# Causal attention: mask, norm factor and row maximum in one VectorE operation, and a reordered top-2 prologue

## What was changed

The query table `cosw`/`sinw` is built with `-SCALE`, so the scores come out negated. One `tensor_tensor_reduce` on VectorE computes `out = (scores + above) * r` into SBUF and the minimum of `out` into `minus_highest`. The exponential reads that SBUF copy with scale -1 and that minimum as its bias. The mask matmul and ScalarE's product for the bias go. The scores of unit u+2 wait for the VectorE operation of unit u, not for its exponential. `above` becomes a 128 x 512 fp32 table, and its bf16 copy and that of `ident` go. In the prologue, the combine weights, their transposes and the first `b2` product move ahead of the row lists; `place_weights` moves ahead of `row_tokens` and takes three small operations from `weights`; ScalarE's first two weight splits move behind the copies of the transposed combine weights.

```diff
-                if n == 0:
-                    act.wait_ge(s["r_ready"], g * 2 + 2)
-                act.wait_ge(s["negmax_done"], u + 1)
-                act.activation(bias[:, slot:slot + 1], negmax[:, slot:slot + 1], ACT.Copy,
-                               scale=r[:, b % 4, n % 2, n // 2:n // 2 + 1]).then_inc(s["bias_ready"], 1)
-                act.wait_ge(s["bias_ready"], u + 1)
+                act.wait_ge(s["highest_done"], u + 1)
...
-                act.activation(probs[:, slot, 0:keys], banks[slot][:, 0:keys], ACT.Exp,
-                               bias=bias[:, slot:slot + 1], scale=r[:, b % 4, n % 2, n // 2:n // 2 + 1],
+                act.activation(probs[:, slot, 0:keys], minus_scores[:, slot, 0:keys], ACT.Exp,
+                               bias=minus_highest[:, slot:slot + 1], scale=-1.0,
...
-                at_least(pe, s["exp_done"], u - 1)
+                at_least(pe, s["highest_done"], u - 1)
...
-                        both(kT, ALL, b % 2, slice(0, keys)), True, False, shared=True)
-                pe.matmul(out[:, keys - P:keys], ident16[:], above16[:], start=False, stop=True,
-                          skip_group_check=True).then_inc(s["scores_ready"], 1)
+                        both(kT, ALL, b % 2, slice(0, keys))).then_inc(s["scores_ready"], 1)
...
+                if n == 0:
+                    v.wait_ge(s["r_ready"], g * 2 + 2)
                 v.wait_ge(s["scores_ready"], u + 1)
-                at_least(v, s["bias_ready"], u - 1)
-                v.tensor_reduce(negmax[:, slot:slot + 1], banks[slot][:, 0:keys], AX_X, ALU.max,
-                                negate=True).then_inc(s["negmax_done"], 1)
+                at_least(v, s["exp_done"], u - 1)
+                v.tensor_tensor_reduce(minus_scores[:, slot, 0:keys], banks[slot][:, 0:keys],
+                                       weights.above[:, KEYS - keys:], r[:, b % 4, n % 2, n // 2:n // 2 + 1],
+                                       MASKED, ALU.add, ALU.min,
+                                       minus_highest[:, slot:slot + 1]).then_inc(s["highest_done"], 1)
...
-            split_w(0)
-            split_w(1)
             act.wait_ge(s["route_matmuls"], routed["combineT"])
             for half in range(2):
                 act.activation(logitsT[:, half], banks[6 + half][0:ED, :], ACT.Copy).then_inc(s["combineT_copied"], 1)
-            split_w(2)
-            split_w(3)
+            for q in range(4):
+                split_w(q)
...
+            pe.wait_ge(s["combine_ready"], 1)
+            for t in range(TILES):
+                ins = pe.transpose(banks[6 + t // HT][0:ED, t % HT * P:t % HT * P + P], combine[:, t, :], ident[:])
+            ins.then_inc(s["route_matmuls"], 1)
+            sum_b2(0)
             for u in range(PICKS):
...
-            pe.wait_ge(s["combine_ready"], 1)
-            for t in range(TILES):
-                ins = pe.transpose(banks[6 + t // HT][0:ED, t % HT * P:t % HT * P + P], combine[:, t, :], ident[:])
-            ins.then_inc(s["route_matmuls"], 1)
...
+            for i in range(1, 4):
+                sum_b2(i)
...
             weights()
+            combined()
             places()
-            combined()
+            place_weights()
             row_tokens()
-            place_weights()
+            add_b2(0)
             w_lo(0)
             w_lo(1)
             row_weights()
-            for i in range(4):
+            for i in range(1, 4):
                 add_b2(i)
```

More of the change, by code:

```diff
@@ L54 @@
 LN_EPS = 1e-5
-MASKED = -float(2 ** 100)
+MASKED = float(2 ** 100)
 class Count:
@@ L619, in _ @@
             unit(1, 1, True)
-            attention_weights.split_hi(act, ident)
+            attention_weights.split_hi(act)
             with act.Fori(0, PAIRS) as i:
@@ L781, with __init__ @@
 class AttentionWeights:
-    def __init__(self, sb, sb_till_split, sem, dram):
+    def __init__(self, sb, sem, dram):
         self.raw = sb("c_w_raw", [P, WQ + 2 * WK], F32)
@@ L790, in __init__ @@
         self.headnorm = sb("headnorm", [P, 2, HD], F32)
-        self.above16 = sb("above_bf16", [P, P], BF16)
-        self.ident16 = sb("ident_bf16", [P, P], BF16)
-        self.above = sb_till_split("above", [P, P], F32)
+        self.above = sb("above", [P, KEYS], F32)
         self.w_loaded, self.wo_loaded = sem("c_w_loaded"), sem("c_wo_loaded")
@@ L797, in __init__ @@
         self.w_hi, self.w_lo = sem("c_w_hi"), sem("c_w_lo")
-        self.constants_ready = sem("c_constants_ready")
         self.parts = [slice(part * WQ, part * WQ + WQ) for part in range(2)]
@@ L805, in __init__, with split_hi @@
                       (self.above[:], dram["above"], self.tables_loaded)]
[L807 to L810, removed]
+    def split_hi(self, act):
         act.wait_ge(self.w_loaded, 16)
@@ L856, in attention @@
         cos, sin, headnorm = weights.cos, weights.sin, weights.headnorm
-        above16, ident16 = weights.above16, weights.ident16
         cosw = [sb(f"cosw_{n}", [P, 2, HD], F32) for n in "qk"]
@@ L873, in attention @@
         V = pair("V", [P, 4, 2, 2, HD])
-        negmax = sb("negmax", [P, 2], F32)
-        bias = sb("exp_bias", [P, 2], F32)
+        minus_scores = sb("minus_scores", [P, 2, KEYS], F32)
+        minus_highest = sb("minus_highest", [P, 2], F32)
         total = sb("exp_total", [P, 2, UNITS], F32)
@@ L892, in attention @@
             means_done r_ready roped rope_added qk_ready
-            qk_turned qkT_hi qkT_lo v_hi v_lo scores_ready negmax_done bias_ready exp_done rtotal_done
+            qk_turned qkT_hi qkT_lo v_hi v_lo scores_ready highest_done exp_done rtotal_done
             p_turned pT_hi pT_lo pv_done oT_hi oT_lo out_done out_added"""
@@ L1190, in _ @@
             project(1, 1, 1, (2, 3), first_banks[1, 1])
-            pe.wait_ge(weights.constants_ready, 2)
             pe.wait_ge(s["copied"], 3)
@@ L1326, in _ @@
             H2 = HD // 2
-            for m, scale in ((0, SCALE), (1, 1.0)):
+            for m, scale in ((0, -SCALE), (1, 1.0)):
                 wide = headnorm[:, m:m + 1, :].to_broadcast([P, 2, HD])
@@ L1529, in top2_ffn @@
         routed = {n: i + 1 for i, n in enumerate("""logitsT_half0 logits_half0 logitsT_half1 logits_half1 counts
-            ranks row_tokens combineT row_weights b2_of_tiles0 b2_of_tiles2 b2_of_tiles4 b2_of_tiles6""".split())}
+            ranks combineT b2_of_tiles0 row_tokens row_weights b2_of_tiles2 b2_of_tiles4 b2_of_tiles6""".split())}
         own = Count(sem("d_vector_own"))
@@ L1716, in turn_logits, with sum_b2 @@
                 ins.then_inc(s["route_matmuls"], 1)
+            def sum_b2(i):
+                for t in (2 * i, 2 * i + 1):
+                    pe.wait_ge(s["combineT_copied"], t // HT + 1)
+                    ins = pe.matmul(banks[2 + i][:, t % 2 * D:t % 2 * D + D],
+                                    logitsT[:, t // HT, t % HT * P:t % HT * P + P], start.b2[:],
+                                    start=t % 2 == 0, stop=t % 2 == 1, skip_group_check=True)
+                ins.then_inc(s["route_matmuls"], 1)
             pe.wait_ge(s["gw_lo"], 1)
@@ L1837, in weights @@
                 own.settle(v)
[L1838 to L1841, removed]
             def places():
@@ L1897, in place_weights @@
             def place_weights():
+                own.tick(v.tensor_copy(weight_hi[:], weight[:]))
+                own.settle(v)
+                own.tick(v.tensor_copy(values[:, :, 0], f32(weight_hi[:])))
+                own.tick(v.tensor_tensor(values[:, :, 1], weight[:], f32(weight_hi[:]), ALU.subtract))
+                own.settle(v)
                 wide = [P, PICKS, 2, ROWS]
@@ L1987, in program @@
                 sb_part = lambda n, s, d: part.enter_context(nc.sbuf_tensor(n, s, d))
-                weights = AttentionWeights(sb, sb_part, sem, dram)
+                weights = AttentionWeights(sb, sem, dram)
                 routed = RoutedStart(sb_part, sem, dram, iota)
@@ L2038 @@
     lay["headnorm"] = np.stack([np.broadcast_to(a[f"L1_xattn_{n}_norm_w"], (P, HD)) for n in "qk"], 1)
-    lay["above"] = np.triu(np.full((P, P), MASKED, np.float32), 1)
+    lay["above"] = np.concatenate([np.zeros((P, KEYS - P)), np.triu(np.full((P, P), MASKED), 1)], 1).astype(np.float32)
     def of_pair(w1, w2, j):
```

## The computation

```python
q, k, k_ctx = rms_norm(q, q_norm_w), rms_norm(k, k_norm_w), rms_norm(k_ctx, k_norm_w)
q, k = q*cos + rotate_half(q)*sin, k*cos + rotate_half(k)*sin
k_full, v_full = concat([k_ctx, k]), concat([v_ctx, v])        # 256 + 256 keys
scores = einsum('blhd,bmhd->bhlm', q, k_full) * scale + mask   # causal over the last 256 keys
out = einsum('bhlm,bmhd->blhd', softmax(scores), v_full)
x = x + out.reshape(B, L, 16*128) @ wo
# then
weights, selected = top_k(softmax(layernorm(x) @ gate_w + gate_b), 2)   # renormalised
h = gelu(einsum('nd,edf->enf', layernorm(x), w1) + b1)
x = x + einsum('ne,end->nd', comb, einsum('enf,efd->end', h, w2) + b2)
```

## Where the time went without the edit

| | |
|---|---|
| median of 3 runs | 892.27 us |
| profiled execution, own time / span | 893.72 us / 891.9 us |
| TensorE matmul busy | 812.1 us, 91% |
| VectorE busy | 714.3 us, 80% |
| ScalarE busy | 499.6 us, 56% |
| GpSimd busy | 350.8 us, 39% |
| granted TensorE clock, mean | 0.955 |
| attention units | from about 266 us to about 665 us |
| top-2 prologue | from about 665 us to about 708 us |

### Its profile

One profiled execution on the slowest core, in us unless ns is written; L12 is line 12 of the kernel. 1 busy time (PEld: TensorE's weight loads), 2 busy tenths in 40 slices (PEclk: granted clock), 3 DMA queues, 4 the chain that ended last, 5 costly groups with the idle time before them and its releaser, 6 DMA issues. The chain is left out here.

```text
span 891.9 us, 15859 instructions
## 1 busy us (share of the span) xinstructions
PE 812.1 (91%) x5183; PEld 701.1 (79%) x5183; DVE 714.3 (80%) x1456; ACT 499.6 (56%) x1079; POOL 350.8 (39%) x404
## 2 busy tenths in 40 slices
PE   4898999999667999999999999999975899999995
PEld 3676788888555888888888888887753799999995
DVE  5775798887896898889888998898776488888882
ACT  2112433223136786778776777777623387777772
POOL 2101122122345665466554565554010344455423
PEclk9998999999889999999999999999985699999998
DMA  6001011110100010001000100000024678799832
GB/s 225 1 0 36 19 53 37 52 53 18 47 1 1 25 48 1 1 16 34 25 1 1 41 3 1 1 1 1 1 70 168 205 231 225 176 263 232 218 61 25
DMA packets 24248, 58.37 MB, mean 65 GB/s; under 512 B 5160, under 2 KB 11696, under 8 KB 23664
## 3 DMA queue, kind: packets, MB, share of 16 engines
q1 hardware_dynamic: 18128, 48.56, 17.0%
q0 software_dynamic: 5760, 7.87, 5.6%
q10 hardware_dynamic: 288, 1.05, 0.4%
HBM read 51.43 MB, written 6.03 MB: 64 GB/s over the span
## 5 line engine op out<-in xcount | busy, mean ns | idle before, releaser
L1042 ACT ACTIVATE PT_hi<-bank 128x384 fp32r<-128x384 f32 (+1 forms) x128 | 69.8, 545 | 85.2 <-PE bank L1147 85.1
L1034 ACT ACTIVATE probs<-bank,exp_bias,r 128x384 f32<-128x384 f32 (+1 forms) x128 | 92.9, 726 | 4.2
L1298 DVE TENSOR_REDUCE negmax<-bank 128x1 f32<-128x384 f32 (+1 forms) x128 | 78.8, 616 | 10.6 <-PE bank L1138 10.4
L1581 POOL DMA_INDIRECT out_x<-d_y_rows,d_scatter_index x30 | 50.8, 1693 | 90.8 <-DVE d_y_rows L1796 86.2
L1305 DVE TENSOR_TENSOR PT_lo<-bank,PT_hi 128x384 fp32r<-128x384 f32 (+1 forms) x128 | 78.9, 616 | 9.3 <-ACT PT_hi L1042 9.3
L1777 DVE TENSOR_TENSOR d_w_lo<-d_w_raw,d_w_hi 128x1024 fp32r<-128x1024 f32 x60 | 73.4, 1225 | 7.3 <-ACT d_w_hi L1610 6.7
L957 POOL TENSOR_TENSOR r<-means,c_minus_half 128x6 f32<-128x6 f32 x32 | 46.0, 1436 | 69.2 <-DVE means L1262 69.2
L88 PE MATMUL bank<-d_hT_of_slot_hi,d_w_lo 128*128 128x256 f32 x240 | 69.4, 289 | 2.7 <-DVE d_hT_of_slot_lo L1787 2.7
L948 POOL TENSOR_TENSOR squares<-q_rows 128x512 f32<-128x512 f32 x32 | 33.3, 1042 | 97.4 <-ACT kv_rows L999 96.5
L1147 PE MATMUL bank<-ident,probs 128*128 128x128 f32 x448 | 70.3, 274 | 0.8 <-DVE PT_lo L1305 0.8
L89 PE MATMUL bank<-d_hT_of_slot_lo,d_w_hi 128*128 128x256 f32 x240 | 68.3, 284 | 0.0
(11 more groups left out here) (269 smaller groups left out, 2800.4 us busy)
## 6 DMA issues: line engine op xcount, KB each, us to landing
d_w_raw<-in_wd SPq DMA_DIRECT2D x60, 512.0 KB, 5.1
b_w_raw<-in_wb SPq DMA_DIRECT2D x17, 384.0 KB, 3.1
c_w_raw<-in_wqkv SPq DMA_DIRECT2D x4, 1024.0 KB, 4.9
c_wo_raw<-in_wo SPq DMA_DIRECT2D x4, 512.0 KB, 3.7
ctxT_raw<-in_ctxT ACTq DMA_DIRECT2D x2, 512.0 KB, 6.9
x<-in_x SPq DMA_DIRECT2D x2, 512.0 KB, 7.2
h_rows<-h SPq DMA_DIRECT2D x2, 512.0 KB, 5.6
out_x<-x SPq DMA_DIRECT2D x1, 1024.0 KB, 8.3
```

What stands on the lines that cost most here:

```text
L1034: act.activation(probs[:, slot, 0:keys], banks[slot][:, 0:keys], ACT.Exp, bias=bias[:, slot:slot + 1], scale=r[:, b % 4, n % 2, n // 2:n / ...
L1042: act.activation(PT[0][:, n // 4, 0:kt, n // 2 % 2, j * P:j * P + P], banks[2 + j][:, 0:kt * P].rearrange("p (k n) -> p k n", k=kt), ACT.C ...
L1298: v.tensor_reduce(negmax[:, slot:slot + 1], banks[slot][:, 0:keys], AX_X, ALU.max, negate=True).then_inc(s["negmax_done"], 1)
L1581: p.indirect_dma_start(out=out, in_=y[:, i % 2, t, :], in_offset=None, compute_op=ALU.add, out_offset=bass.IndirectOffsetOnAxis(ap=scatter ...
```

## A guess before measuring

TensorE was taken to bound attention, with VectorE a close second. From 892.3 us the forecast took 7 us for the mask, 1 us for the waits and 3.5 us for the prologue: about 881 us, range 872 to 890.

## On the chip

Faster: a run takes 2.8% less time than it did.

| | before | after |
|---|---|---|
| median | 891.88 us (4 runs) | 867.17 us (4 runs, 864.66 to 868.13) |
| ratio, 95% interval | | 0.9716 (0.969 to 0.974) |
| span of the profiled execution | 891.9 us | 865.0 us |
| TensorE / VectorE busy | 812.1 / 714.3 us | 793.8 / 719.6 us |
| ScalarE busy | 499.6 us | 456.9 us |

The kernel is faster by 24.7 us, where 11 were forecast. The last row locates it: the 128 units of attention took 377.1 us before and take 354.7 us now, 22.4 us less.

The account below looks back on a forecast made before the run.

Parts of the forecast that it names:

- ScalarE's bias product goes, but ScalarE is not the bound: Attention: ScalarE, busy 27.93 us in a typical 40, loses its bias product; nothing was counted in the sum for that.
- VectorE's price: Attention: third operand and accumulator add an estimated 0.1 to 0.15 us a unit, 13 to 19 us more VectorE work.
- Most of the 9 us of waits will come back as waits for VectorE: Attention: scores no longer wait for the exponential, about 9 us over all, but only 1 us of it is counted as gain.
- the 35 us of the forecast: Attention: VectorE had about 4 us in 40 free, some 35 us over the stage, so its added work fits.
- the mask product: Attention: one 128-column matmul leaves each of 128 units, about 54 ns each, 7 us less.
- The prologue: Top-2 prologue: eight transposes and a quarter of the b2 matmuls leave TensorE's chain, 3.5 us less.
- The slower ending: Attention: fused operation at twice the reduction, 77 us of VectorE against 35 free, about 930 us; slower had chance 0.12.

## Review

### Why the prediction was right in its direction and wrong in its size

**What the change gained.** The two largest parts are removals of about the same size, 13 to 14 us of the 24.7 together (differences here are ratios to the kernel before on the same chip, times 892 us, so they can differ from those of the medians by 1 us). The mask product: the kernel before without it took 884.27 us (8.1 us less), the kernel after with it put back 874.48 us (6.5 us more). The one-column ScalarE operation between maximum and exponential: with one put back alone, the kernel after took 874.21 us, 6.3 us more. The earlier release of the score banks is worth about 2.3 us (869.32 us with the scores waiting for the exponential again), at the edge of what was measured. The new prologue alone, on the kernel before, gave 888.94 us, 2.9 us less. These add to 18 to 20 of the 24.7 us.

**The step that failed** is "ScalarE's bias product goes, but ScalarE is not the bound", which put nothing into the sum for it. It was worth about 6.3 us, by a stand-in that is shorter than the old operation (199 ns against 291). ScalarE was busy 74% of the stage (277.4 of 377 us), so it set no pace by its total, but the operation delayed others in two ways.

First, ScalarE works through its static order, and the bias product and the exponential of the next unit stand ahead of its halves of the transposes, queries, keys and outputs, which VectorE subtracts from and TensorE multiplies. With a one-column operation back, TensorE's weight loads waited 11.0 us for the transposes' half instead of 5.2, and VectorE 3.7 us for the outputs' half, a wait that was 8.4 us before and is no longer listed after the change.

Second, it lies between the maximum and the exponential. With the scores made to wait for the exponential again, TensorE and its weight loads waited 3.3 and 6.8 us for it; with the operation back as well, 8.4 and 19.7 us, against 11.4 and 20.0 before the change.

The cost in time is shown by the run; that it comes about in these two ways is read from the waits. One wait doesn't fit: VectorE waited 10.1 us for the keys' half before and 0.4 after, but only 1.6 us with the operation back and 0.3 us with the operation and the wait back. That wait went for another reason, which stays open.

**VectorE's price was too high.** Forecast were 13 to 19 us of added work, 0.1 to 0.15 us a unit that no row of the trace before stood behind; its busy time in attention rose by 5.4 us (326.9 to 332.3). The fused operation is 61 ns longer at 512 columns than the reduction, and the 85 ns read of the minimum starts together with the next operation, so from start to start a unit paid 0.07 us, some 9 us over 128 units. The Trainium skill, page "VectorE: DVE Perf Modes", section "Two Vector instructions with no wait between them", states that an operation that also writes out its accumulator is two instructions; the trace agrees, with 128 reads of 76 to 91 ns.

**"Most of the 9 us of waits will come back as waits for VectorE"** left 1 us for the earlier release; 2.3 us was measured. The direction of the replacement was right: TensorE now waits 7.5 us for `OT_lo`, VectorE's low half of the outputs. But VectorE had more room for its added work than the 35 us of the forecast: it had been idle 50 us, in part waiting for ScalarE; 22 us of idle time is left.

**Right in size, the first partly by luck:** the mask product was forecast at 7 us, from 54 ns a matmul, and measured at 6.5 to 8.1 us. But TensorE's busy time over the units of attention fell by 12.4 us when it was left out (363.7 to 351.3) and rose by 11.4 us when it was put back (343.4 to 354.8), 89 to 97 ns each; about 4.5 us of that was made up by TensorE's idle time. A price that was too low and a return of waits that was left out nearly cancelled. The prologue was forecast at 3.5 us and gave 2.9 alone; in the kernel after, the stretch from the first matmul of the row lists to the first expert product is 16.1 us, from 19.7. The slower ending, a fused operation at twice the reduction, did not come: 744 ns against 683.

**What stays open:** 5 to 7 us of the gain are in none of the single edits. The exponential reads SBUF with a constant scale in 668 ns on average, where it read PSUM with a scale per query in 726 ns, and the stand-in of 199 ns is 92 ns shorter than the old bias product; either may hold part of it. Neither was tried alone, nor was the fused operation itself, whose longer time works against the gain. Each of the four single prices is also uncertain by some 2 us, so part of the remainder may be no more than that, or the parts may not add.

### What to carry to other kernels

An engine that is busy three quarters of a stage can still cost time with every short operation in its queue, if the two busiest engines take their inputs from it in order: look in the waits for who waits on it, and don't price a removed operation by its engine's share of the span. The waits say where to look; the price here, 6.3 us, came from putting the operation back alone. When a change adds work to the second-busiest engine and takes work from the one that feeds it, weigh the new work against the idle time that the feeder had caused. And price an accumulator operation from start to next start, not by the sum of its two instructions.

### What the runs showed of the hardware

- `tensor_tensor_reduce` with a table in SBUF, scores in PSUM and a factor per partition ran at 744 ns for 512 columns and 611 ns for 384, that is 1.04 ns a column between the two sizes, the same as the reduction (683 and 549 ns, 1.05 ns a column); only its fixed part is longer. The read of its accumulator hid behind the start of the next operation.
- A bf16 matmul of 128 columns between fp32r matmuls looked dear in the trace: its weight load did not start ahead of time (TensorE's loads stood idle 26.8 us before 123 of them), and the matmul behind it started late. Taking 128 of them out gave only 6.5 to 8.1 us, 51 to 63 ns each. TensorE's busy time over the units changed by more, 89 to 97 ns each, and its idle time made up the difference.
